# Second attention: a new order of key tiles, denominators, values and mask products

## What was changed

In the second attention:

- The scores of key tile 1 come first, in banks 6 and 7, then those of key tile 0, in banks 2 and 3, in two parts with a unit of the maxima between them. Tiles 2 and 3 follow in banks 6 and 7. The exponentials follow the same order. The transposed maxima move to bank 2 and the denominators to bank 3.
- The probabilities of key tiles 0 and 1 have two buffers in turn, the second in `PR[3]`.
- The denominators of a round are formed on TensorE in the round after it, and the reciprocal on VectorE comes behind the reductions of the maxima. Normalization and the copies of the reciprocals are left as they are.
- The products with the values of a round stand in one burst behind the projections. GpSimd masks both parts ahead of its sums.
- The second half of the causal mask products covers 64 columns in each block in place of 128.

```diff
--- before.py
+++ after.py
@@ -224,7 +224,9 @@
         QH, QL, KH, KL = (slot[3 * k:3 * k + 3] for k in range(4))
         MX = slot[12:14]
         ONE = slot[14][:, 0:P]
-        P0, P1, P2, DS = PR[0][:, 0:2, :], PR[0][:, 2:4, 0:N - P], PR[1][:, 0:2, :], PR[1][:, 2:4, 0:N - P]
+        P01 = [PR[0], PR[3]]
+        P0, P1 = [p[:, 0:2, :] for p in P01], [p[:, 2:4, 0:N - P] for p in P01]
+        P2, DS = PR[1][:, 0:2, :], PR[1][:, 2:4, 0:N - P]
         Z = [PR[2][:, r, :] for r in R]
         RD = [PR[2][:, 2 + r, :] for r in R]
         VB = XA[:].rearrange("p b t d -> p (b t d)").rearrange("p (t e) -> p t e", t=TT)
@@ -239,7 +241,7 @@
         pSel = [(bank[7], bank[5]), (bank[3], bank[2]), (bank[7], bank[7]), (bank[7], bank[7])]
         SET = [0, 1, 0, 0]
         BEFORE = [-1, -1, 0, 2]
-        bM, bS, bL, bO, bZ, bT, bD = BANKS[:, 0:2, :], BANKS[:, 2:4, :], BANKS[:, 6:8, :], bank[4], bank[5], bank[6], bank[7]
+        bM, bS, bL, bO, bZ, bT, bD = BANKS[:, 0:2, :], BANKS[:, 2:4, :], BANKS[:, 6:8, :], bank[4], bank[5], bank[2], bank[3]
 
         first_in = sem("first_in")
         tables_in = sem("tables_in")
@@ -396,7 +398,7 @@
 
         def spread_bank(i, c=0):
 
-            return bM[:, 0, :] if i == NP - 2 else (bT, bS[:, 0, :])[c]
+            return bM[:, 0, :] if i == NP - 2 else (bL, bS)[c][:, 0, :]
 
         def out_bank(i, c=0):
 
@@ -588,7 +590,7 @@
             def mask_probs(i, part):
 
                 pool.wait_ge(b_exp, 3 * i + part + 2)
-                blocks = [PR[0][:, :, 0:P]] if part == 0 else                     [P2[:, h, :].rearrange("p (a n) -> p a n", n=P)[:, 0:TT:TT - 1, :] for h in R]
+                blocks = [P01[i % 2][:, :, 0:P]] if part == 0 else                     [P2[:, h, :].rearrange("p (a n) -> p a n", n=P)[:, 0:TT:TT - 1, :] for h in R]
                 for to in blocks:
                     last = nc.gpsimd.affine_select(out=to, in_=to, compare_op=ALU.is_ge, fill=0.0, base=0,
                                                    pattern=[[0, 4 // len(blocks)], [1, P]], channel_multiplier=-1)
@@ -598,7 +600,7 @@
 
                 pool.wait_ge(probs_masked, 2 * i + 1)
                 wait(pool, den_done, i)
-                nc.gpsimd.tensor_tensor(DS, P0[:, :, P:N], P1, ALU.add).then_inc(den_step, 1)
+                nc.gpsimd.tensor_tensor(DS, P0[i % 2][:, :, P:N], P1[i % 2], ALU.add).then_inc(den_step, 1)
 
             def den_rest(i):
                 pool.wait_ge(probs_masked, 2 * i + 2)
@@ -650,10 +652,9 @@
             bias_out(0, 1)
             for i in range(NP):
                 mask_probs(i, 0)
+                mask_probs(i, 1)
                 if i < NP - 1:
                     den_first(i)
-                mask_probs(i, 1)
-                if i < NP - 1:
                     den_rest(i)
             for c in range(FU):
                 roots(1, c)
@@ -937,11 +938,13 @@
                     for h in R:
                         row = slice(h * DB, (h + 1) * DB)
                         if part == 0:
-                            where = to[:, h, :].rearrange("p (a n) -> p a n", n=P)[:, 0:TT:TT - 1, :]
-                            last = nc.tensor.matmul(where, TRI[row, half, 0:P], TRI[row, half, P:].rearrange("p (a n) -> p a n", n=P),
+                            where = to[:, h, :].rearrange("p (a n) -> p a n", n=P)[:, 0:TT:TT - 1, half * DB:]
+                            above = TRI[row, half, P:].rearrange("p (a n) -> p a n", n=P)[:, :, half * DB:]
+                            last = nc.tensor.matmul(where, TRI[row, half, 0:P], above,
                                                     start=False, stop=(half == 1), skip_group_check=True)
                         else:
-                            last = nc.tensor.matmul(to[:, h, qt * P:(qt + 1) * P], TRI[row, half, 0:P], TRI[row, half, P:2 * P],
+                            last = nc.tensor.matmul(to[:, h, qt * P + half * DB:(qt + 1) * P], TRI[row, half, 0:P],
+                                                    TRI[row, half, P + half * DB:2 * P],
                                                     start=False, stop=(half == 1), skip_group_check=True)
                 last.then_inc(sm_filled, 1)
 
@@ -953,36 +956,38 @@
                     last = nc.tensor.transpose(bT[:, qt * P:(qt + 1) * P], NM[i % 2][:, qt, :], IDENT)
                 last.then_inc(nm_turned, 1)
 
-            def scores_b(i, part):
+            def scores_b(i, part, steps=range(4)):
                 r = i % 3
-                if part == 0:
+                if part == 1:
                     pe.wait_ge(b_lo, 2 * i + 2)
                     pe.wait_ge(max_in, i + 1)
                     wait(pe, b_exp, 3 * i)
-                elif part == 1:
-                    wait(pe, recip_done, i)
+                elif part == 0:
+                    wait(pe, recip_done, i - 1)
                 else:
                     pe.wait_ge(b_exp, 3 * i + 1)
-                to = bL if part == 1 else bS
+                to = bS if part == 0 else bL
                 for kt in (part,) if part < 2 else (2, 3):
                     q0 = min(kt * P, 2 * P)
                     at = 2 * P if kt == 3 else 0
                     keys = slice(kt * P, (kt + 1) * P)
-                    for step, (k, q) in enumerate(((KH, QH), (KH, QL), (KL, QH), (None, None))):
+                    for step in steps:
+                        k, q = ((KH, QH), (KH, QL), (KL, QH), (None, None))[step]
                         for h in R:
                             row = slice(h * DB, (h + 1) * DB)
                             weights = ONE[row, :] if k is None else k[r][row, keys]
                             moving = MX[i % 2][row, q0:N] if k is None else q[r][row, q0:N]
                             last = nc.tensor.matmul(to[:, h, at:at + N - q0], weights, moving, start=(step == 0 and kt < 3),
                                                     stop=(step == 3), skip_group_check=True)
-                last.then_inc(st_filled, 1)
+                if 3 in steps:
+                    last.then_inc(st_filled, 1)
 
             def pv_b(i, kt):
                 pe.wait_ge(probs_masked, 2 * i + 1 + kt // 2)
                 if kt == 0:
                     wait(pe, z_copied, i)
                 for h in R:
-                    probs = (P0[:, h, :], P1[:, h, :], P2[:, h, 0:2 * P], P2[:, h, 3 * P:N])[kt]
+                    probs = (P0[i % 2][:, h, :], P1[i % 2][:, h, :], P2[:, h, 0:2 * P], P2[:, h, 3 * P:N])[kt]
                     v = VB[:, kt, (2 * i + h) * DB:(2 * i + h + 1) * DB]
                     last = nc.tensor.matmul(bZ[h * DB:(h + 1) * DB, kt * P:N], v, probs,
                                             start=(kt == 0), stop=(kt == TT - 1), skip_group_check=True)
@@ -991,9 +996,11 @@
             def denominators(i):
                 wait(pe, recip_done, i)
                 pe.wait_ge(den_step, 3 * i + 3)
+                if i + 1 < NP:
+                    pe.wait_ge(b_exp, 3 * i + 5)
                 for h in R:
                     for t in range(TT):
-                        sums = P0[:, h, 0:P] if t == 0 else DS[:, h, (t - 1) * P:t * P]
+                        sums = P0[i % 2][:, h, 0:P] if t == 0 else DS[:, h, (t - 1) * P:t * P]
                         last = nc.tensor.matmul(bD[32 * t:32 * t + 32, 0:P], GATHER[:, h, :], sums,
                                                 start=(h == 0), stop=(h == 1), skip_group_check=True)
                 last.then_inc(den_done, 1)
@@ -1109,16 +1116,16 @@
                 ahead, nxt = i + 2 < NP, i + 1 < NP
                 if nxt:
                     smax_unit(i + 1, 0)
-                scores_b(i, 0)
                 scores_b(i, 1)
-                if not nxt:
-                    spread(i - 1)
+                scores_b(i, 0, range(0, 2))
                 if nxt:
                     smax_unit(i + 1, 1)
+                scores_b(i, 0, range(2, 4))
                 scores_b(i, 2)
                 if nxt:
                     smax_unit(i + 1, 2)
-                pv_b(i, 0)
+                if i > 0:
+                    denominators(i - 1)
                 if i > 1:
                     out_product(i - 2)
                 if nxt:
@@ -1126,10 +1133,12 @@
                 if ahead:
                     project_b(i + 2, 0)
                     project_b(i + 2, 1)
-                pv_b(i, 1)
-                pv_b(i, 2)
-                pv_b(i, 3)
-                denominators(i)
+                pv_b(i, 0)
+                if not nxt:
+                    spread(i - 1)
+                for kt in range(1, TT):
+                    pv_b(i, kt)
+            denominators(NP - 1)
             out_product(NP - 2)
             for c in range(FU):
                 spread(NP - 1, c, range(c, TT, FU))
@@ -1266,11 +1275,13 @@
                 nc.scalar.activation(MX[i % 2], bT, ACT.Copy).then_inc(max_in, 1)
 
             def exp_b(i, part):
-                act.wait_ge(st_filled, 3 * i + part + 1)
-                if part == 0:
```

(20 more changed lines are left out.)

## The program it belongs to

```python
def _L0_attn_b_ref(residual, Wq, Wk, Wv, Wo, bq, bk, bv, bo):
    q = jnp.einsum('bsd,hda->bhsa', residual, Wq) + bq[None, :, None, :]
    k = jnp.einsum('bsd,hda->bhsa', residual, Wk) + bk[None, :, None, :]
    v = jnp.einsum('bsd,hda->bhsa', residual, Wv) + bv[None, :, None, :]
    scale = 1.0 / jnp.sqrt(jnp.float32(q.shape[-1]))
    scores = jnp.einsum('bhsa,bhta->bhst', q, k) * scale
    causal = jnp.tril(jnp.ones((s, s), dtype=bool))
    masked = jnp.where(causal, scores, jnp.float32(-100000.0))
    pattern = jax.nn.softmax(masked, axis=-1)
    z = jnp.einsum('bhst,bhta->bsha', pattern, v)
    return jnp.einsum('bsha,had->bsd', z, Wo) + bo
...
x = x + _L0_attn_b_ref(_layernorm(x, axis=-1), ...)
```

## Where the time went without the edit

| | |
|---|---|
| time before, median of 3 runs | 223.29 us (222.81 to 224.33) |
| span of the profiled execution, slowest core | 220.4 us (cores 217.9 to 220.4) |
| TensorE matmul busy | 203.3 us (92%) |
| VectorE busy | 136.4 us (62%) |
| ScalarE busy | 124.5 us (56%) |
| GpSimd busy | 100.6 us (46%) |
| granted TensorE clock, slowest core | 0.983 (median of its die 0.995) |

### Its profile

One profiled execution on the slowest core, in us unless ns is written; L12 is line 12 of the kernel. 1 busy time (PEld: TensorE's weight loads), 2 busy tenths in 40 slices (PEclk: granted clock), 3 DMA queues, 4 the chain that ended last, 5 costly groups with the idle time before them and its releaser, 6 DMA issues.

```text
span 220.4 us, 4746 instructions; the slowest of 8 cores (217.9 to 220.4 us)
## 1 busy us (share of the span) xinstructions
PE 203.3 (92%) x1801; PEld 132.5 (60%) x1801; DVE 136.4 (62%) x298; ACT 124.5 (56%) x219; POOL 100.6 (46%) x149
## 2 busy tenths in 40 slices
PE   6998969999998889989889999999999999989994
PEld 6976444443343344528766757567677776666884
DVE  3877875996888775503747547474746647335751
ACT  2237984577777747975376655553535355445080
POOL 6363599999500001840630072826455372821270
PEclk9999995999999999999999999999999999999999
DMA  5899400000100000000000001533424151600001
GB/s 133 283 271 285 179 0 1 3 0 0 32 7 0 3 0 3 1 4 3 0 0 0 3 0 11 38 23 29 31 20 35 15 42 12 42 2 3 1 4 48
DMA packets 8934, 8.65 MB, mean 39 GB/s; under 512 B 1104, under 2 KB 7248, under 8 KB 8784
## 3 DMA queue, kind: packets, MB, share of 16 engines
q1 hardware_dynamic: 8912, 8.35, 20.8%
HBM read 6.31 MB, written 0.26 MB: 30 GB/s over the span
## 4 chain that ended last, share of the span: by engine, by line
PE 44%; issue 18%; POOL 18%; ACT 9%; DVE 8%; ACTq 0%; POOLq 0%; DVEq 0%
POOL a_probs L609 6%; POOL a_probs L601 6%; PE bank L784 5%; PE bank L728 5%; PE bank L750 4%; PE bank L774 4%; POOL a_probs L593 4%; PE bank L863 2%; ACT a_probs L1209 2%; DVE a_neg_max L1428 2%; PE bank L976 2%; PE bank L685 2%; PE bank L676 2%; ACT a_o_t L1167 1%; PE bank L1013 1%
## 5 line engine op out<-in xcount | busy, mean ns | idle before, releaser
L1428 DVE TENSOR_REDUCE a_neg_max<-bank 128x1 f32<-128x512 f32 x64 | 40.6, 682 | 10.7 <-PE bank L728 10.7
L1209 ACT ACTIVATE a_probs<-bank 128x1024 f32<-128x1024 f32 x32 | 32.5, 1027 | 14.2 <-PE bank L774 14.0
L1274 ACT ACTIVATE a_probs<-bank 128x1024 f32<-128x1024 f32 (+1 forms) x24 | 22.0, 951 | 20.7 <-PE bank L976 19.9
L593 POOL TENSOR_SCALAR_AFFINE_SELECT a_probs<-a_probs 128x256 f32<-128x256 f32 (+1 forms) x24 | 11.2, 484 | 45.5 <-ACT a_probs L1274 45.5
L564 POOL TENSOR_TENSOR f_rstd<-f_var,minus_half 128x2 f32<-128x2 f32 x8 | 5.5, 704 | 46.1 <-DVE f_var L1472 46.1
L1546 DVE TENSOR_REDUCE a_neg_max<-bank 128x2 f32<-128x768 f32 (+1 forms) x16 | 17.5, 1092 | 8.4 <-PE bank L944 8.2
L987 PE MATMUL bank<-a_probs,x_all 128*64 128x512 f32 (+3 forms) x128 | 20.8, 445 | 0.0
L784 PE MATMUL bank<-a_probs,a_v_stack 128*32 128x512 f32 x128 | 17.9, 604 | 0.8 <-ACT a_probs L1209 0.8
L1259 ACT ACTIVATE b_q<-bank,later_consts 128x512 fp32r<-128x512 f32 x10 | 6.9, 688 | 14.4 <-PE bank L910 14.2
L609 POOL TENSOR_TENSOR a_probs<-a_probs 128x512 f32<-128x512 f32 (+1 forms) x14 | 14.1, 1007 | 1.1
L976 PE MATMUL bank<-b_k,b_k 64*128 64x256 f32 (+2 forms) x88 | 14.0, 321 | 0.0
(11 more groups left out here) (201 smaller groups left out, 497.4 us busy)
## 6 DMA issues: line engine op xcount, KB each, us to landing
x_all<-in_x_all SPq DMA_DIRECT2D x3, 512.0 KB, 8.7
a_probs<-b_recip_den SPq DMA_DIRECT2D x48, 32.0 KB, 3.2
b_raw<-in_wqk_b SPq DMA_DIRECT2D x1, 1024.0 KB, 15.1
wide_consts<-in_wide SPq DMA_DIRECT2D x1, 704.0 KB, 11.1
x_all<-in_x_all SPq DMA_DIRECT2D x2, 256.0 KB, 2.9
fc_q<-in_fc_q SPq DMA_DIRECT2D x2, 256.0 KB, 12.3
b_raw<-in_wv_b SPq DMA_DIRECT2D x1, 512.0 KB, 12.1
b_wo<-in_wo SPq DMA_DIRECT2D x1, 512.0 KB, 11.9
```

The source lines that it names most:

```text
L593: last = nc.gpsimd.affine_select(out=to, in_=to, compare_op=ALU.is_ge, fill=0.0, base=0, pattern=[[0, 4 // len(blocks)], [1, P]], channel_ ...
L1209: nc.scalar.activation(PR[kt][:, a:a + HALF + 1:HALF, :], score_slot(n), ACT.Exp, scale=SCALE_A).then_inc(exp_done, 1)
L1274: nc.scalar.activation(to, src, ACT.Exp, scale=SCALE_B).then_inc(b_exp, 1)
L1428: nc.vector.tensor_reduce(NMW[g % 2][:, qt, 32 * p:32 * p + 1], pM[n % 3][:], AX.X, ALU.max, negate=True)\
```

## Measured

Run time went up by 6.8%.

The changed kernel takes 238.65 us (236.77 to 239.18, 4 runs) against 223.63 us (222.81 to 224.33, 4 runs) for the kernel before. The ratio is 1.0678, with a 95% interval of 1.0632 to 1.0723: 15.0 us slower. One of the four runs of a kernel further down (six copies a round), at 231.67 us, counts as slow, as it is over 1.5% above the fastest of its kernel, and is left out of its median.

The account below looks back on a forecast made before the run. The prediction took the one-round loop through the reciprocal copies as the limit, in place of TensorE. To 223.3 us it added 10.8 (4.4 later, 9.8 for five loops, 3.4 back), about 234 us, range 229 to 238.

Parts of the forecast that it names:

- The loop: Second attention: reciprocal, copies, normalization, reductions and reciprocal close a one-round cycle of 12.2 us, above 10.24, so TensorE waits.
- TensorE alone: Second attention: without the 0.28 us exponential wait, a round falls to about 9.9 us, the kernel to 220.5 us.
- The copies are long ... about 7.7 us: Reciprocal copies in the second attention: eight issues of 0.582 us and 3.2 us to landing, about 7.7 us.
- five loops of 12.2 us: Second attention: five turns at 12.2 us in place of 10.24 add 9.8 us.
- The second size: End of second attention: sixth reciprocal to last denominators takes 12.6 us in place of 16.0, so 3.4 come back.
- The first term: Second attention, start: round 1's reciprocal ends 4.4 us later, 5.2 later in the round, 0.8 gained in round 0.

## Afterwards

### Why the prediction was wrong in size and right in kind

**The main cause.** The change put the reciprocal of the denominators behind both large reductions on VectorE and left the normalization in front of them, so the eight DMA copies between the two became a link in a loop that closes once a round. On core 3 the loop took 12.4 to 12.8 us where a round had taken 10.24. With four of the eight copies left out the kernel took 221.65 us in place of 238.65, with six left in it took 227.78 us (in both a part of z is scaled by old data), and with normalization moved behind the reciprocal and all eight copies kept it took 226.67 us. The last of these keeps the new banks, the order of the key tiles, the double buffers and the late denominators; only the output product moved with the normalization, and that left TensorE with a new wait of 0.75 us a round. The two others touch nothing but the copies.

**The loop.** The prediction named this loop and its links: reciprocal, copies, normalization, the two large reductions, reciprocal. Right: on core 3 normalization waited for its copies in each of the six rounds (1.15 to 3.22 us in the five loops), and normalization to end of reciprocal took 4.35 to 4.6 us against the 4.5 us added up from the rows.

**TensorE alone.** The prediction had TensorE fall to about 9.9 us a round, and the kernel to 220.5 us if the copies landed early. With four copies it was 9.91 us, and 221.65 us for the kernel, so this term was sized right, and without the wait for the copies the change would be worth about 2 us.

**The step that failed: "The copies are long ... about 7.7 us", and with it five loops of 12.2 us.** The copies took 8.1 to 8.4 us from the end of the reciprocal to the start of normalization on core 3. The terms given for the 7.7 us, eight issues of 0.582 us and 3.2 us to landing, already add up to 7.9. The path is another: the last copy waits for the seven issues before it, with 0.04 us between them, and one of the seven took 0.88 to 1.08 us in each of the six rounds; then this copy took 3.35 to 3.53 us to land, and not 3.2. Five loops took 62.96 us, where 61 were forecast. The five rounds before the change had taken 50.67 us, not 51.2, since the first of them was shorter. So this term was 12.3 us and not 9.8 (13.0 in the mean of the eight cores).

**The second size: what comes back at the end.** The prediction gave 12.6 us from the end of the sixth reciprocal to the last denominators, in place of 16.0. It was 218.01 - 202.94 = 15.1 us on core 3 against 16.3 before, so 1.3 us came back and not 3.4. The largest part of the 2.5 us above the 12.6 is TensorE's clock. While the last round waited for its copies, TensorE stood still for 2.9 us, and then, behind one output product, worked at half clock. Stretches of the changed kernel on core 3: length, then TensorE, its weight loads, VectorE, ScalarE and GpSimd as busy us with the count of instructions, then granted clock, DMA share and GB/s:

```profile
210.00:211.00 1.00, 0.00 (x0) 0.00 (x0) 0.00 (x0) 0.99 (x2) 0.34 (x1) 1.00 0.24 15
...
212.00:213.00 1.00, 1.00 (x10) 0.88 (x11) 1.00 (x2) 0.00 (x0) 0.00 (x0) 0.91 0.06 16
213.00:214.00 1.00, 1.00 (x4) 0.18 (x4) 0.90 (x2) 0.00 (x0) 0.00 (x0) 0.50 0.00 0
214.00:215.00 1.00, 1.00 (x5) 0.21 (x2) 0.64 (x2) 0.00 (x0) 0.00 (x0) 0.50 0.00 0
215.00:216.00 1.00, 1.00 (x5) 1.00 (x6) 0.00 (x0) 0.00 (x0) 0.00 (x0) 0.50 0.00 0
```

A granted clock of 0.50 is the lower of its two levels, 1.2 GHz. The first values took 1.97 us where 1.08 us is their time at full clock, and the spread product 1.84 us where it is 1.16: 1.6 us together. Filled with products that keep TensorE busy, the same wait left the clock at full and the two at 1.08 and 1.16 us; the last two reciprocals came 5.6 us apart in the mean of the eight cores, and 6.8 without the filling. The time of the kernel, 239.47 us with the filling, does not show it. The forecast had no term for what a new wait does to the clock behind it. The Trainium skill, page "TensorE: Matmul & The Clock Gate", section "What's actually happening", says that the idle array falls to 1.2 GHz; by that rule the trace agrees in kind, though here the fall is seen behind only some of the waits.

**The first term.** The first reciprocal came 5.0 us later on core 3 (139.03 against 134.03; 4.8 in the mean of the eight cores), forecast 4.4.

**The sum.** On core 3: 5.0 + 12.3 - 1.3 = 16.0 us, and its span grew by 16.1 us. The forecast had 4.4 + 9.8 - 3.4 = 10.8. The medians of the times differ by 15.0 us, and 238.65 us lies 0.65 us above the forecast range. The copies were sized by a typical duration where the path adds up the long ones too, and the half clock was not in the sum at all.

### What to carry to other kernels

When an instruction moves on an in-order engine, look for its consumer in the next turn of the loop: latency that was free becomes the length of a turn once producer and consumer stand in one cycle. Add up that cycle and compare it with the time of a turn, as here 12.6 us against 10.2; small transfers issued one by one on a queue count in full, with the slow issues among them. If a forecast brings new idle time to TensorE, put a price on the clock behind it, and if an instruction is moved out of a slot, ask what wait it had been filling: one output product moved opened a wait of 0.75 us a round.

### What was not expected of the hardware

Half clock was not confined to the last round. In the second attention of the changed kernel every core fell to a granted clock of 0.50 at least three times, for about 3 to 7 us each time, behind a wait of TensorE. The kernel before, the one with four copies and the one with the normalization behind the reciprocal have no such stretch there on any core, and the one with six copies has one, on one core. Inside the loop it cost little: on core 3 the last maximum products took 0.65 and 0.20 us where they take 0.50 and 0.12 at full clock, 0.2 us of a turn of 12.84.

A fall did not follow every wait. Core 3 of the changed kernel, the products behind two waits, then the clock behind each (it stood at 0.50 from about 175.3 to 178.6 us):

```profile
175.09 0.65 PE L934 MATMUL bank<-b_q,b_q 64*128 64x512 f32 x2 [2.44 <-DVE a_neg_max L1557]
...
200.21 0.49 PE L934 MATMUL bank<-b_k,b_q 64*128 64x512 f32 x2 [2.30 <-DVE a_neg_max L1557]
```

```profile
177.00:178.00 1.00, 1.00 (x5) 1.00 (x6) 1.00 (x2) 0.00 (x0) 0.88 (x1) 0.50 0.00 0
...
200.00:202.00 2.00, 1.79 (x28) 1.36 (x29) 1.31 (x3) 0.00 (x0) 0.71 (x2) 1.00 0.00 0
```

In the last round the two last reciprocals lay 5.5 us apart on three of the eight cores of the changed kernel and 7.0 to 8.4 us on five. The three had been at half clock in the round before, so TensorE came later to its last wait, stood still there for 1.3 to 1.7 us and not for 2.8 to 2.9, and kept the full clock behind it. With six copies this wait was 1.3 to 1.4 us, and all eight cores took 5.5 us. The same program differs in this way by up to 3 us between cores in its last round.
